# A fused attention and expert layer on eight cores: output additions moved ahead of the last scatters, a finer finish and a finer routing

### Which function is being tuned?

```python
xn = layernorm(x)                       # x: (8, 4096, 1024) f32
Q, K, V = xn@Wq.T + bq, xn@Wk.T + bk, xn@Wv.T + bv
attn = softmax(Q @ K.T / 32) @ V        # full attention in each sequence
chosen = argmax(xn @ gate_w.T)          # one of 8 experts for each row
out = x + attn + (xn + expert_w[chosen] @ xn)
```

### What does the change do?

The first expert tile starts one step earlier (C0 from 125 to 124), and with it every expert job. Routing starts at step 102 instead of 106, in 16 pieces instead of 12, and the gate units run at 6/5 instead of 9/8 of a unit in a step. The weights' rows are computed ahead of the rows' permutation and gathered first. Block 14's two output additions, which were left until all scatters were issued, are issued together once 37 of the 39 scatters are out. The last tile is finished in five pieces, the last two of 256 columns, and its first half waits only for the first of the two loads.

```diff
-R0 = 106
-C0 = R0 + 19
+R0 = 102
+C0 = 124
-ROUTE_AT = {R0 + s: k for k, s in enumerate((0, 3, 4, 5, 6, 7, 8, 9, 10, 11, 12, 15))}
+ROUTE_AT = {R0 + s: k for k, s in enumerate((0, 1, 3, 4, 5, 7, 8, 9, 10, 11, 12, 13,
+                                         14, 15, 16, 18))}
-    return min(4 * NT, min(8, (c + LEAD) // 2) + max(0, c - G0) * 9 // 8)
+    return min(4 * NT, min(8, (c + LEAD) // 2) + max(0, c - G0) * 6 // 5)
+PIECES = ((0, 0, 512), (0, 512, 512), (1, 0, 512), (1, 512, 256), (1, 768, 256))
...
-            sy.dma_start(fin[:, 0:D], out_h[S - 256:S - 128, :]).then_inc(ld_fin, 16)
-            sy.dma_start(fin[:, D:2 * D], out_h[S - 128:S, :]).then_inc(ld_fin, 16)
-            for n in range(4):
-                q, h = divmod(n, 2)
+            sy.dma_start(fin[:, 0:D], out_h[S - 256:S - 128, :]).then_inc(ld_fin[0], 16)
+            sy.dma_start(fin[:, D:2 * D], out_h[S - 128:S, :]).then_inc(ld_fin[1], 16)
+            for n, (q, o, w) in enumerate(PIECES):
                 sy.wait_ge(v_fin, n + 1)
...
-                if c == R0 + 16:
+                if c == R0 + 18:
                     g.wait_ge(v_perm, 1)
+                    g.wait_ge(t_inv, 1)
+                    g.wait_ge(cw, 16 * 32)
+                    gather_w(0, 0)
+                    gather_w(0, 1)
+                if c == R0 + 19:
                     for p in range(4):
                         g.wait_ge(st_xnb[p], 16 * 8)
                     g.wait_ge(ld_z, 32)
+                    g.wait_ge(v_perm, 2)
                     gather_x(0)
...
-                if owed and (scattered in (0, NX) or (c == issued + 2 and scattered < NX - 2)):
+                due = int(bool(owed) and (scattered in (0, NX) or (
+                    c == issued + 2 and scattered < NX - 1)))
+                if due and scattered == NX - 2:
+                    due = len(owed)
+                for _ in range(due):
                     b, q = owed.pop(0)
                     base_stored(2 * b + q)
                     all_scattered()
...
-            v.wait_ge(ld_fin, 32)
-            for n in range(4):
-                q, h = divmod(n, 2)
-                v.wait_ge(t_fin, max(n, 1))
-                if n == 0:
-                    v.wait_ge(v_l, NB)
+            v.wait_ge(v_l, NB)
+            for n, (q, o, w) in enumerate(PIECES):
+                v.wait_ge(t_fin, (1, 1, 2, 3, 3)[n])
+                v.wait_ge(ld_fin[q], 16)
...
-                if c == R0 + 14:
+                if c == R0 + 17:
                     t.wait_ge(v_inv, 4)
```

More of the change, by code:

```diff
@@ L294, in build_nc @@
         st_out = sem("st_out")
-        ld_fin = sem("ld_fin")
+        ld_fin = [sem(f"ld_fin{q}") for q in range(2)]
         t_fin = sem("t_fin")
@@ L418, in _ @@
             sy.wait_ge(st_y[1], 16 * 19)
-            sy.dma_start(fin[:, 0:D], out_h[S - 256:S - 128, :]).then_inc(ld_fin, 16)
-            sy.dma_start(fin[:, D:2 * D], out_h[S - 128:S, :]).then_inc(ld_fin, 16)
-            for n in range(4):
-                q, h = divmod(n, 2)
+            sy.dma_start(fin[:, 0:D], out_h[S - 256:S - 128, :]).then_inc(ld_fin[0], 16)
+            sy.dma_start(fin[:, D:2 * D], out_h[S - 128:S, :]).then_inc(ld_fin[1], 16)
+            for n, (q, o, w) in enumerate(PIECES):
                 sy.wait_ge(v_fin, n + 1)
[L424 to L427, removed]
+                sy.dma_start(out_h[S - 256 + q * 128:S - 128 + q * 128, o:o + w],
+                             fin[:, q * D + o:q * D + o + w]).then_inc(st_fin, 16)
+            sy.wait_ge(st_fin, 16 * len(PIECES))
         @blk.gpsimd
@@ L791, in _ @@
             I1, I128 = rc[:, 118:150], rc[:, 150:278]
-            PID, SP1, P2 = rc[:, 278:279], rc[:, 279:280], rc[:, 280:281]
+            PID, SP1, P2, A128 = rc[:, 278:279], rc[:, 279:280], rc[:, 280:281], rc[:, 281:282]
             N8, TT8, BI8, B8 = r8[:, 0:8], r8[:, 8:16], r8[:, 16:24], r8[:, 24:32]
@@ L813, in route @@
                     v.tensor_reduce(kmr[:], key3, axis=AX, op=Alu.max)
-                    v.drain()
+                if k == 1:
                     v.tensor_tensor(oh_ie, key3, last(kmr[:], 8),
                                     op=Alu.is_equal).then_inc(v_oh, 1)
-                if k == 1:
+                if k == 2:
                     v.wait_ge(t_cnt, 1)
@@ L823, in route @@
                     v.tensor_reduce(N8, cnt3, axis=AX, op=Alu.add)
-                    v.drain()
+                if k == 3:
                     v.tensor_tensor(exr[:], Fr[:], cpr[:, 0:256], op=Alu.subtract)
@@ L828, in route @@
                     v.tensor_reduce(TT8, cm3, axis=AX, op=Alu.add)
-                    v.drain()
+                if k == 4:
                     v.tensor_tensor_scan(BI8, TT8, TT8, 0.0, op0=Alu.add, op1=Alu.bypass)
+                    v.tensor_tensor(ofr[:], exr[:], cpr[:, 256:512], op=Alu.add)
                     v.drain()
                     v.tensor_tensor(B8, BI8, TT8, op=Alu.subtract)
-                if k == 2:
+                    v.drain()
                     v.scalar_tensor_tensor(
@@ L836, in route @@
                         op0=Alu.mult, op1=Alu.subtract)
-                    v.tensor_tensor(ofr[:], exr[:], cpr[:, 256:512], op=Alu.add)
-                    v.drain()
+                if k == 5:
                     v.tensor_tensor(of3, of3, last(B8, 32), op=Alu.add)
@@ L844, in route @@
                                     axis=AX, op=Alu.add)
-                if k == 3:
+                if k == 6:
                     for i in (NT - 3, NT - 2, NT - 1):
@@ L848, in route @@
                     v.tensor_tensor(T13, last(posr[:], 39), mid(T128, 32), op=Alu.is_ge)
-                if k == 4:
+                if k == 7:
                     v.tensor_reduce(ttr[:], T13, axis=AX, op=Alu.add)
-                if k == 5:
+                if k == 8:
                     v.scalar_tensor_tensor(rr[:], ttr[:], -128.0, posr[:],
@@ L854, in route @@
                     v.tensor_tensor(T13, last(ttr[:], 39), mid(IT, 32), op=Alu.is_equal)
-                if k == 6:
+                if k == 9:
                     v.tensor_scalar(Bv4[:, :, 0, :], T13, PID, None, op0=Alu.mult)
                     v.tensor_tensor(Bv4[:, :, 1, :], T13, last(I1, 39), op=Alu.mult)
-                if k in (7, 8, 9, 10):
-                    s = slice(8 * (k - 7), 8 * (k - 7) + 8)
+                if k in (10, 11, 12, 13):
+                    s = slice(8 * (k - 10), 8 * (k - 10) + 8)
                     v.tensor_tensor(A3[:, s, :], last(rr[:, s], 128), mid(I128, 8),
                                     op=Alu.is_equal).then_inc(v_inv, 1)
[L862 to L876, removed]
+                lo, hi = t39[:, 0:39], t39[:, 39:78]
+                dm, et = t39[:, 78:117], t39[:, 117:156]
+                if k == 14:
+                    ge = Fr[:].bitcast(BF16)[:, 0:39 * 8].rearrange("p (t e) -> p t e", e=8)
                     v.tensor_tensor(ge, last(IT, 8), mid(BI8, 39), op=Alu.is_ge)
@@ L890, in route @@
                     v.tensor_scalar(w3[:, :, 1], et, P2, 1.0, op0=Alu.add, op1=Alu.add)
+                    v.drain()
+                    v.sem_inc(v_perm, 1)
+                if k == 15:
+                    v.wait_ge(t_inv, 1)
+                    v.tensor_copy(t39[:, 0:78], pE[:, 0:78])
+                    v.drain()
+                    v.tensor_scalar(dm, hi, 0.0, SP1, op0=Alu.is_equal, op1=Alu.mult)
+                    v.scalar_tensor_tensor(lo, hi, 128.0, lo, op0=Alu.mult, op1=Alu.add)
+                    v.drain()
+                    v.scalar_tensor_tensor(lo, lo, -128.0, dm, op0=Alu.add, op1=Alu.add)
+                    v.drain()
+                    v.tensor_copy(perm[:], lo)
                     v.drain()
@@ L937, in _ @@
                     route(ROUTE_AT[c])
-            v.wait_ge(ld_fin, 32)
-            for n in range(4):
-                q, h = divmod(n, 2)
-                v.wait_ge(t_fin, max(n, 1))
-                if n == 0:
-                    v.wait_ge(v_l, NB)
-                v.scalar_tensor_tensor(fin[:, n * 512:(n + 1) * 512],
-                                       pO[q][:, h * 512:(h + 1) * 512], linv[:, q:q + 1],
-                                       fin[:, n * 512:(n + 1) * 512],
+            v.wait_ge(v_l, NB)
+            for n, (q, o, w) in enumerate(PIECES):
+                v.wait_ge(t_fin, (1, 1, 2, 3, 3)[n])
+                v.wait_ge(ld_fin[q], 16)
+                f = fin[:, q * D + o:q * D + o + w]
+                v.scalar_tensor_tensor(f, pO[q][:, o:o + w], linv[:, q:q + 1], f,
                                        op0=Alu.mult, op1=Alu.add).then_inc(v_fin, 1)
@@ L1408, in _host_inputs @@
     rc[:, 280] = 2 * p
+    rc[:, 281] = p // 32
     tri = np.zeros((128, 256), f32)
```

### What does the profiler show before the change?

The page is one execution under the profiler, slowest core; times in us unless marked ns, Lnnn a source line. Parts: engine busy times, 40 slices in busy tenths (PEclk is TensorE's granted clock), DMA queues, the critical chain, the costliest instruction groups (busy, mean ns, idle before and its releaser), DMA issues.

```text
span 1356.8 us, 24530 instructions; the slowest of 8 cores (1352.3 to 1356.9 us)
## 1 busy us (share of the span) xinstructions
PE 1322.0 (97%) x8612; PEld 819.1 (60%) x8750; DVE 879.6 (65%) x1378; ACT 572.7 (42%) x767; POOL 437.2 (32%) x395
## 2 busy tenths in 40 slices
PE   6999999999999999999999999999999999999997
PEld 2455444467666666666666666666666666666653
DVE  3798688767787887878878643645454444545363
ACT  4666243434443444444443243434343343434342
POOL 1011000002543545435452424333432433333431
PEclk9999999999999999999999999999999999999999
DMA  9998668852487767677562244474646465663546
GB/s 213 282 258 182 165 194 222 250 186 79 109 158 169 136 138 169 122 183 127 140 142 36 74 75 100 98 146 80 138 73 139 79 141 86 124 133 63 79 66 129
DMA packets 59051, 185.99 MB, mean 137 GB/s; under 512 B 15569, under 2 KB 15953, under 8 KB 56338
## 3 DMA queue, kind: packets, MB, share of 16 engines
q0 software_dynamic: 28768, 86.29, 39.0%
q1 hardware_dynamic: 25984, 83.40, 18.8%
q10 hardware_dynamic: 4178, 14.72, 3.1%
HBM read 202.70 MB, written 87.29 MB: 214 GB/s over the span
## 4 chain that ended last, share of the span: by engine, by line
PE 91%; DMA 3%; DVE 2%; issue 1%; ACT 1%; DVEq 1%; ACTq 0%; POOL 0%; SPq 0%; POOLq 0%
PE pS L1260 30%; PE pO L1277 30%; PE pE L1328 9%; PE pO L1241 5%; PE pO L1159 4%; PE pS L1241 3%; PE pS L1159 2%; PE pO L1217 2%; PE pO L1260 1%; PE pE L1320 1%; DMA Wv<-wvT 1%; DMA xin<-x 1%; DMA fin<-out 1%; PE pS L1217 1%; PE pE L1150 1%
## 5 line engine op out<-in xcount | busy, mean ns | idle before, releaser
L1277 PE MATMUL pO<-V,ring 128*128 128x512 bf16 x1917 | 462.0, 379 | 8.3 <-ACT stag L1096 2.5
L1260 PE MATMUL pS<-Qb,xnT 128*128 128x256 bf16 x3840 | 458.3, 273 | 0.2 <-DVE run L701 0.2
L1260 PEld LDWEIGHTS pS<-Qb,xnT 128*128 128x128 bf16 x3840 | 374.9, 98 | 90.5 <-issue 0.4
L701 DVE TENSOR_TENSOR run<-run,pS 128x512 f32<-128x512 f32 x225 | 154.7, 688 | 321.8 <-ACT ring L1115 314.3
L1115 ACT COPY ring<-pS 128x512 f32<-128x512 f32 x240 | 140.4, 585 | 461.7 <-PE pS L1260 430.6
L1277 PEld LDWEIGHTS pO<-V,ring 128*128 128x128 bf16 x2016 | 195.6, 98 | 198.9 <-issue 6.5
L623 DVE SCALAR_TENSOR_TENSOR dump<-px,nmean,G 128x1024 uint8<-128x1024 f32 x192 | 252.6, 1316 | 26.0 <-DMA px<-x 6.4
L775 DVE TENSOR_TENSOR ring<-ring,pM 128x1024 f32<-128x1024 f32 x128 | 155.3, 1215 | 2.5 <-issue 2.4
L515 POOL DMA_INDIRECT We<-s_W,widx x78 | 86.2, 1105 | 214.4 <-PE pE L1328 144.3
L1127 ACT ACTIVATE ring<-ring,cst_s 128x1024 bf16<-128x1024 f32 x128 | 147.5, 1153 | 2.7 <-DVE ring L775 2.7
L1328 PE MATMUL pE<-We,xgT 128*128 128x512 bf16 x604 | 143.1, 379 | 1.1
(11 more groups left out here) (159 smaller groups left out, 1001.5 us busy)
## 6 DMA issues: line engine op xcount, KB each, us to landing
px<-x SPq DMA_DIRECT2D x64, 512.0 KB, 5.6
xin<-x SPq DMA_DIRECT2D x32, 512.0 KB, 6.5
s_W<-ewp POOLq DMA_DIRECT2D x32, 512.0 KB, 8.8
out<-px SPq DMA_DIRECT2D x32, 512.0 KB, 6.8
out<-stag POOLq DMA_DIRECT2D x30, 512.0 KB, 7.1
s_xnb<-xnb SPq DMA_DIRECT2D x32, 256.0 KB, 5.5
s_Q<-Qst ACTq DMA_DIRECT2D x14, 512.0 KB, 7.3
Qb<-s_Q ACTq DMA_DIRECT2D x14, 512.0 KB, 4.0
```

Of the source, the lines that this page charges most:

```text
L701: v.tensor_tensor(rn, rn, ps, op=Alu.max).then_inc(v_max, 1)
L1260: mm = t.matmul(out, xnT4[:, 2 * k + kt, dc, :], rows[:, dc, :], start=(dc == 0), stop=(dc == 7))
L1277: mm = t.matmul(pO[q][:, h * 512:(h + 1) * 512], ptile(c, kt, q), V3[:, 2 * k + kt, h * 512:(h + 1) * 512], start=(k + kt == 0), stop=(k = ...
```

### How long did it take before?

| what | before |
|---|---|
| time, median of 3 runs | 1358.72 us (1358.34 to 1359.02) |
| profiled execution, its own time | 1358.46 us |
| its span, slowest core (core 7) | 1356.9 us |
| PE busy | 1322.0 us (97%) |
| DVE busy | 879.6 us (65%) |
| ACT busy | 572.7 us (42%) |
| POOL busy | 437.2 us (32%) |

### What was expected?

TensorE was taken to bound the stretches touched. The end came 4.3 us later, the read-back gave back 2.3, the smaller last store perhaps 0.3, issue gaps as much: net 2.0 to 2.8 us longer, 1361.2 us, range 1358.0 to 1363.6.

### Did it help?

Change in run time: +0.25%.

| | time, median | ratio to before (95% interval) |
|---|---|---|
| before | 1358.69 us | |
| after | 1362.46 us | 1.0025 (1.0019 to 1.0032) |

The change costs 3.8 us, or 0.28%. The profiled execution of the changed kernel took 1366.15 us itself, more than the median: its slowest core, core 3, came some 4 us late out of the first projections, in which this change has no part. So instants of two kernels are compared here by their distance from the start of TensorE's last product of scores, as medians of eight cores.

The account below looks back on a forecast made before the run.

Parts of the forecast that it names:

- The row of transfers sets the end: At the end, block 14's additions ahead of scatters 37 and 38, each waiting for the one before: 1345.2, 4.3 us later.
- The read-back then has the queues to itself: At the end, reading back the output takes 5.6 us instead of 7.9, which gives back 2.3 us.
- The idle time at step 240 grows by 1.3 us: TensorE's 1.31 us wait before the last block grows by 1.3 us; the next PV starts near 1315.4.
- The vector fold of 1.59 us may become shorter, worth nothing: Near 773 us, the fold may become shorter by the quieter step beside it; nothing is counted for that.
- VectorE's own 3 us are still behind the loads: At the end, first pieces needn't wait for the second load, but VectorE's 3 us of work still follow the loads.

### Why the direction was right and the sum was off

Terms used here: step 240 is the first step of the last block; the last scores are TensorE's last product of Q and K, 14.1 us ahead of step 240; an expert half is half of the products of one expert tile.

**The main cause.** The time rose by 3.8 us, from 1358.69 to 1362.46, because the two output additions of block 14 were put in front of the last two scatters. The program makes transfers that can touch the same rows of the output wait: scatter 37 waits for both additions, scatter 38 for scatter 37, and the read-back for both scatters. On the slowest core, core 3, that was 9.19 us for the additions, 6.00 and 8.10 for the scatters, then 3.45 for the read-back, all on the chain that ended last. With that one edit alone in the kernel before, the time was 1362.82 us, a ratio of 1.0025 as for the whole change; with it alone taken out of the changed kernel, 1359.64 us, a ratio of 1.0008 (0.9999 to 1.0017), which can't be told from before. In the old order the additions went out behind the read-back.

The other parts about cancel. With the additions in front, the earlier experts cost 1.9 us (1360.54 us with the experts put back one step), and the finer finish seems to give about as much back: that kernel differs from the one with the additions alone only by the finish and by the routing, and the routing alone changed nothing. The intervals of these two overlap (1.0005 to 1.0024 and 1.0013 to 1.0038), but VectorE's first piece comes 3.6 us behind the read-back's issue in the one and 5.1 in the other. What the finish or the earlier experts are worth each by itself in the old order was not run.

**"The row of transfers sets the end": right, and undersized.** The prediction saw this row and put the read-back 29.8 us behind TensorE's first product of step 240 (1345.2 less 1315.4). It came 35.7 us behind it (49.8 behind the last scores, less the 14.1). This is the term that missed. The second addition was issued about 11.5 us behind step 240 instead of 9.2 (the first at 10.6, the two together 1.94 long): the two steps and two expert halves in between took 8.77 us on core 3 and not 6.9, part of them at half the clock. From there to scatter 37 went 9.1 us instead of 7.1, the median of all thirty additions before; and from scatter 37 to scatter 38 went 7.7 us instead of 6.6, since on core 3 some 1 us (0.90 and 1.09) passes between a landing and GpSimd's next scatter, where the sum had 0.3 for all gaps. The last scatter took what was assumed, 6.6 us until the read-back as the median of the cores' own values (6.1 to 8.2). The Trainium skill, DMA: Bandwidth & Descriptors, section "Anatomy of one DMA — SWDGE (gpsimd) path", gives 2.0 us and the bytes at 436 GB/s for a transfer issued by GpSimd; for the two additions, 1.05 MB, that makes an estimate of 4.4 us. The trace shows 7.9 to 9.5 us for them in the chains of the eight cores, so it does not agree for these additions into DRAM, and the measurement decides.

**"The read-back then has the queues to itself": right, and also undersized.** It was given 5.6 us; from its issue to VectorE's first piece went 3.8 us, against 7.5 before. Not all of the 7.5 was the load: on four of the eight cores VectorE's first piece followed TensorE's row sums, with the read-back landed after 4.5 to 4.7 us. And the prediction gave the last store only 0.3 us for its smaller size, where the time from VectorE's end to the last instruction fell from a median of 4.5 to 2.5 us: the additions had been in the way of the stores too (4.5 us to land before, 2.1 after). The two misses have opposite signs. Counted from the first product of scores, the read-back went out 10.7 us later than before, not 4.3; of that 6.2 us came back behind it, not 2.3. What is left is 4.5 us by the medians of the cores and 3.8 in the measured time, against a forecast of 2.0 to 2.8 (1361.2 us, 2.5 over before): that it came so near is luck, since one miss hid most of the other. The prediction gave a slower kernel a chance of 0.44, and 0.46 to a time within 0.2% of before. The Trainium skill, the same page, section "SWDGE vs HWDGE vs iDMA", says that the queues that software and hardware fill are served in turn by each DMA engine. The trace is in line with it, though it shows the cost and not the turns: on the cores shown 6.6 us for the read-back beside 1.05 MB on the software queue and 3.9 us without it.

**"The idle time at step 240 grows by 1.3 us": right.** It went from 1.31 to 2.56 us, for the reason given: one expert half of 1.73 us fewer behind the last scores, one transpose of 0.45 more. The half itself was only moved, as the prediction said: the last scores came 1.6 us later. But the price of the idle time was not in full in the sum. Behind the longer idle time the granted clock fell to 0.50 (1.2 GHz) for over 3 us, which the prediction did not have. That made TensorE's end 51.7 us behind the last scores, where cores that kept the clock after the same idle time ended at 50.2, and held up the expert half that the additions follow. With the experts put back one step the idle time was 1.30 us and the time 1360.54 us.

**"The vector fold of 1.59 us may become shorter, worth nothing": right.** It took 0.47 us after, and 0.46 with the routing alone, which left the time unchanged.

**What was not foreseen at all: the wait of 1.7 us at step 104**, where TensorE needs the one-hot rows (which mark each row's expert) before VectorE has them. It cost nothing: with the routing alone the kernel took 1359.05 us beside 1359.04. Waits of 1.3 us at step 108 and 1.2 us in front of step 112 went away in exchange; the stretch from the first to the last product of scores took 979.1 us with it and 979.4 before.

**"VectorE's own 3 us are still behind the loads": right.** The five pieces took 2.85 us, one after another, behind the loads. That the first pieces needed only the first load did help: 3.8 us from issue to first piece, against 5.1 in the kernel with the additions alone, which waits for both loads. These 1.3 us about pay for TensorE's coming 1.6 us later to its last scores, so the full change is no slower than the additions alone.

### What carries over to other kernels?

Work off the critical path is not free to move forward when it shares an order with something that is on the path: count what must wait for it, transfer by transfer, with the time of the same kind of transfer under the same company. Two accumulating transfers issued together took 7.9 to 9.5 us where the median of all was 7.1, and the issue of each dependent scatter added about 1 us. And a filler that is pulled ahead of a wait lengthens the wait by what it filled, here by 1.25 us, so look at what is left behind it.

### What did the runs show of the hardware?

**The same idle time, two clocks.** In the kernel with the additions put back every core's TensorE stood idle 2.56 or 2.57 us in front of step 240. On cores 1, 3, 4, 5 and 7 the granted clock then fell to 0.50; on cores 0, 2 and 6 it stayed at 1.00. Core 0, the microsecond behind it:

```profile
1315.00:1316.00 1.00, 0.77 (x4) 0.32 (x4) 1.00 (x2) 1.00 (x3) 1.00 (x1) 1.00 0.77 242
```

Core 1 of the same execution:

```profile
1315.00:1316.00 1.00, 1.00 (x4) 0.45 (x3) 1.00 (x2) 1.00 (x2) 0.67 (x1) 0.50 0.38 152
```

TensorE's end came 50.1 to 50.2 us behind the last scores on the three cores and 51.5 to 51.9 on the five, so the drop costs 1.4 us. In the changed kernel all eight cores ended late, at 51.4 to 51.8 us. Behind an idle time of 1.31 us none did: the end was at 50.6 us on every core of the kernel before. What made the three cores differ is not shown. The Trainium skill, TensorE: Matmul & The Clock Gate, section "What's actually happening", says that the low clock is the default which activity lifts, and that where it changes differs from run to run of one kernel. The trace is in line with the first, with 0.50 behind the idle time and 0.95 some 4 us later under full work; for the second it has a difference between cores of one execution, three of eight that kept the clock.

**Company on the queues.** The same four stores of 256 KB took 3.6 to 4.5 us to land on the eight cores beside the two additions (the kernel before) and 2.1 to 2.4 us without them (the kernel with the additions alone). The read-back took 4.5 to 7.1 us beside them, with four cores near 4.6 and four near 7, and 3.9 to 5.0 us without. So company can cost the read-back over 2 us, and on half the cores cost it next to nothing; what decides between them no run here shows.
